# Rank-ordered rows of Q from 0/1 products placed at each tile's first rank

## The diff under test

h times a 0/1 matrix gives a tile's rows in rank order, as columns, which ScalarE places in `acc` at the tile's first rank. The 0/1 matrix is made from `node_rank`, each node's place behind its tile's first rank; the last hop's spread product brings it as one more column, which ScalarE copies out in every hop. P is made first, 14 batches, with the placing in the same batches; Q is made afterwards, 15 batches, from `acc`. Q's biases move to a row of ones beside the edge attributes. Q's three parts are made by ScalarE and VectorE in turn, with two buffers. `acc` is cleared by ScalarE after Q's products, no longer by GpSimd. The convolution's gathers wait for P as before.

```diff
@@ products: sync engine @@
-            sp.dma_start(node_dram.rearrange("r o -> o r"), acc[FEAT:FEAT + 1, :]).then_inc(node_stored, 16)
...
-                sp.dma_start(h_table_v[:, a:z1, :], h[:, a:z1, :]).then_inc(table_ready, 8 * NBATCH)
...
+            for b in range(NBATCH):
+                sp.wait_ge(p_kept, b + (CREDIT + 1))
+                sp.dma_start(src_table_v[:, b * BATCH:(b + 1) * BATCH, :], rows_out[b % 2]).then_inc(p_stored[b % 2], 16)
+            for b in range(RBATCH):
+                sp.wait_ge(q_kept, b + (CREDIT + 1))
+                sp.dma_start(rank_v[:, b * BATCH:(b + 1) * BATCH, :, :], parts_out[b % 2]).then_inc(q_stored[b % 2], 16)
@@ gpsimd @@
-            nc.gpsimd.memset(acc[0:FEAT, :], 0.0).then_inc(acc_zero, 1)
...
-                for m in range(BATCH):
-                    gather(node_rows_at[:, s, m, :], h_table, node_idx[:, s, m:m + 1], node_rows[s][m])
...
-            pool.wait_ge(p_stored, 16 * (CREDIT + NBATCH))
+            for n in range(2):
+                pool.wait_ge(p_stored[n], 16 * (CREDIT + NBATCH // 2))
@@ scalar @@
             def keep_batch(n, k, s):
                 act.wait_ge(batch_done, n + (CREDIT + 1))
+                nc.scalar.copy(node_rank[:, bass.ds(k * BATCH, BATCH)], ps_b[s][:, :, FEAT + 1])
                 nc.scalar.copy(h[:, bass.ds(k * BATCH, BATCH), :], ps_b[s][:, :, 0:FEAT]).then_inc(batch_kept, 1)
...
+            def copy_nodes(b, s):
                 act.wait_ge(p_turned, b + (CREDIT + 1))
+                act.wait_ge(p_done, b + (CREDIT - 1))
+                nc.scalar.copy(turned[s][0:FEAT, :, :], ps_a[0][0:FEAT, :, :]).then_inc(p_copied, 1)
+
+            def place_ranks(b):
+                windows = window_ranks(ACT_ENGINE, b, range(BATCH))
+                act.wait_ge(hot_summed, b * 2 + 1)
+                for m, rank in windows:
+                    if m == BY_BANK:
+                        act.wait_ge(hot_summed, b * 2 + 2)
+                    ins = nc.scalar.copy(acc[0:FEAT, bass.ds(rank, P)], ps_a[1][0:FEAT, m, :])
+                    if m in (BY_BANK - 1, BATCH - 1):
+                        ins.then_inc(ranks_placed, 1)
...
+            def first_part(b, s):
+                act.wait_ge(q_done, b + 1)
+                act.wait_ge(q_stored[s], (b - s) * 8 + 16 * CREDIT)
+                nc.scalar.copy(parts_out[s][:, :, 0, :], ps_b[s]).then_inc(part0_made, 1)
+
+            def second_part(b, s):
+                act.wait_ge(rest_made, b + 1)
+                nc.scalar.copy(parts_out[s][:, :, 1, :], rest[s]).then_inc(part1_made, 1)
+
+            def clear_ranks(b):
+                nc.scalar.copy(acc[0:FEAT, b * BP:(b + 1) * BP], zeros).then_inc(acc_cleared, 1)
@@ tensor @@
-                    mm = pe.matmul(ps_b[s][:, m, 0:FEAT], spread[s][:, m, :], turned[s][:, m, 0:FEAT], start=True, stop=True)
+                    mm = pe.matmul(ps_b[s][:, m, 0:FEAT + 2], spread[s][:, m, :], turned[s][:, m, 0:FEAT + 2], start=True, stop=True)
...
             def turn_nodes(b):
...
+                    mm = pe.transpose(ps_a[0][0:FEAT, m, :], h[:, b * BATCH + m, :], ident[:, :])
                 mm.then_inc(p_turned, 1)
 
+            def sum_ranks(b):
+                pe.wait_ge(hot_ready, b + 1)
                 for m in range(BATCH):
+                    if b and m in (0, BY_BANK):
+                        pe.wait_ge(ranks_placed, b * 2 - (1 if m == 0 else 0))
+                    mm = pe.matmul(ps_a[1][0:FEAT, m, :], h[:, b * BATCH + m, :], hot[b % 2][:, m, :], start=True, stop=True)
+                    if m in (BY_BANK - 1, BATCH - 1):
+                        mm.then_inc(hot_summed, 1)
+
+            def project_nodes(b):
+                pe.wait_ge(p_copied, b + 1)
+                pe.wait_ge(p_kept, b + (CREDIT - 1))
+                for m in range(BATCH):
+                    mm = pe.matmul(ps_b[b % 2][:, m, :], turned[b % 2][0:FEAT, m, :], w_src[:, :], start=True, stop=True)
+                mm.then_inc(p_done, 1)
+
+            def project_ranks(b):
+                if b >= 2:
+                    pe.wait_ge(rest_made, b - 1)
+                for m in range(BATCH):
+                    at = (b * BATCH + m) * P
+                    mm = pe.matmul(ps_b[b % 2][:, m, :], acc[0:FEAT, at:at + P], w_dst[:, :], start=True, stop=True)
+                mm.then_inc(q_done, 1)
...
+            for b in range(NBATCH + 1):
+                if b < NBATCH:
+                    turn_nodes(b)
+                if b:
+                    project_nodes(b - 1)
+                if b < NBATCH:
+                    sum_ranks(b)
@@ vector @@
+            def make_hot(b):
+                if b >= 2:
+                    dve.wait_ge(hot_summed, (b - 1) * 2)
+                for m in range(BATCH):
+                    k = b * BATCH + m
+                    ins = v.tensor_scalar(hot[b % 2][:, m, :], iota[:, :], node_rank[:, k:k + 1], None, ALU.is_equal)
+                ins.then_inc(hot_ready, 1)
 
             def keep_products(b):
+                dve.wait_ge(p_done, b + (CREDIT + 1))
+                dve.wait_ge(p_stored[b % 2], b // 2 * 16 + 16 * CREDIT)
+                v.tensor_copy(rows_out[b % 2], ps_b[b % 2]).then_inc(p_kept, 1)
...
+            def take_rest(b):
+                dve.wait_ge(part0_made, b + 1)
+                v.tensor_tensor(rest[b % 2], ps_b[b % 2], parts_out[b % 2][:, :, 0, :], ALU.subtract).then_inc(rest_made, 1)
+
+            def third_part(b):
+                dve.wait_ge(part1_made, b + 1)
+                s = b % 2
+                v.tensor_tensor(parts_out[s][:, :, 2, :], rest[s], parts_out[s][:, :, 1, :], ALU.subtract).then_inc(q_kept, 1)
```

More of the change, by code:

```diff
@@ L38 @@
 EARLY = 2
+BY_BANK = 4
 EPS = 1e-5
@@ L110, in build @@
         small_i = sb("small_i", [P, 2], I32)
-        node_f = sb("node_f", [P, RT])
-        node_i = sb("node_i", [P, RT], I32)
-        node_idx = sb("node_idx", [P, 2, BATCH], I32)
+        node_rank = sb("node_rank", [P, NT])
         w_src = sb("w_src", [FEAT, F2])
-        w_dst = sb("w_dst", [FEAT + 1, F2])
+        w_dst = sb("w_dst", [FEAT, F2])
         w_edge = sb("w_edge", [P, F2])
@@ L130, in build @@
         rows_out = [batch_of(scratch, 2), batch_of(scratch, 3)]
-        p_stage = batch_of(scratch, 3)
+        hot = [batch_of(pick[:, :, :, :].rearrange("p q j c -> p (q j c)"), n) for n in range(2)]
         squares = [flat[:, 0:(NT // 2) * FEAT].rearrange("p (k f) -> p k f", f=FEAT),
                    scratch[:, 0:(NT // 2) * FEAT].rearrange("p (k f) -> p k f", f=FEAT)]
-        node_rows_at = first_dst[:, 0:2 * BATCH * FEAT].rearrange("p (s m f) -> p s m f", s=2, m=BATCH)
-        parts_out = first_dst[:, 2 * BATCH * FEAT:2 * BATCH * FEAT + 3 * BP // 2].bitcast(BF16).rearrange(
-            "p (m n c) -> p m n c", m=BATCH, n=3)
+        zeros = first_dst[0:FEAT, 0:BP]
+        parts_out = [a.bitcast(BF16).rearrange("p (m n c) -> p m n c", m=BATCH, n=3)
+                     for a in (first_dst[:, BP:BP + 3 * BP // 2], scratch[:, 0:3 * BP // 2])]
         Q_WIN = 2 * GROUP * 3 * F2 // 2
-        rest = w[:, Q_WIN:Q_WIN + BP].rearrange("p (m c) -> p m c", m=BATCH)
+        rest = [w[:, Q_WIN:Q_WIN + BP].rearrange("p (m c) -> p m c", m=BATCH), batch_of(scratch, 2)]
         G1 = GROUP * P
@@ L145, in build @@
         pick_t = scratch[:, 4 * G1:5 * G1].bitcast(BF16).rearrange("p (s j c) -> p s j c", s=2, j=GROUP)
-        rows = first_dst[:, 2 * BATCH * FEAT + 3 * BP // 2:2 * BATCH * FEAT + 3 * BP // 2 + G1].bitcast(BF16).rearrange(
+        rows = first_dst[:, BP + 3 * BP // 2:BP + 3 * BP // 2 + G1].bitcast(BF16).rearrange(
             "p (s e) -> p s e", s=2)
@@ L231, in build @@
         residual_done = sem("residual_done")
[L232 to L236, removed]
+        hot_ready = sem("hot_ready")
+        hot_summed = sem("hot_summed")
+        ranks_placed = sem("ranks_placed")
         squares_ready = sem("squares_ready")
@@ L239, in build @@
         x_added = sem("x_added")
-        q_turned = sem("q_turned")
-        q_copied = sem("q_copied")
         q_done = sem("q_done")
         q_kept = sem("q_kept")
-        q_stored = sem("q_stored")
+        q_stored = [sem(f"q_stored_{s}") for s in range(2)]
         f_staged = sem("f_staged")
@@ L253, in build @@
         p_kept = sem("p_kept")
-        p_stored = sem("p_stored")
-        split_steps = sem("split_steps")
+        p_stored = [sem(f"p_stored_{s}") for s in range(2)]
+        part0_made = sem("part0_made")
+        rest_made = sem("rest_made")
+        part1_made = sem("part1_made")
+        acc_cleared = sem("acc_cleared")
         group_loaded = [sem(f"group_loaded_{s}") for s in range(2)]
@@ L275, in build @@
         src_table_v = src_table.rearrange("(k p) f -> p k f", p=P)
[L276 removed]
+        rank_v = dst_by_rank.rearrange("(j p) (n f) -> p j n f", p=P, n=3)
         block = ctx.enter_context(nc.Block())
@@ L353, in _ @@
                                  h[:, bass.ds(b * BATCH, BATCH), :]).then_inc(table_ready, 16)
```

(110 more changed lines are left out.)

20 lines of the change are left out of this document (2 added, 18 removed).

## The program it belongs to

```python
h = relu(layernorm(x))
for _ in range(3):
    h = segment_sum(h[src] * edge_weight[:, None], dst)
x = x + h
h = relu(layernorm(x))
z = concatenate([h[dst], h[src], edge_attr])          # 64 + 64 + 32
msg = sigmoid(z @ Wf + bf) * softplus(z @ Ws + bs)
out = x + relu((segment_sum(msg, dst) + h) @ Wm + bm)
```

## The kernel as it stood

| what | value |
|---|---|
| time, median of 3 (lowest to highest) | 16410.32 us (16392.08 to 16414.51) |
| profiled execution: time, span | 16401.09 us, 16399.3 us |
| GpSimd busy | 12204.5 us, 74% of the span |
| TensorE matmul busy | 9607.3 us, 59% |
| VectorE busy | 7362.6 us, 45% |
| ScalarE busy | 5515.8 us, 34% |
| chain that ended last, by engine | POOL 67%, issue 25%, DVE 2%, POOL's queue 2%, PE 2%, DMA 1% |
| gathers of the hops (line 430) | 9375, 956 ns each |
| gathers of the convolution (line 430) | 3125, 972 ns each |
| mean granted TensorE clock | 0.591 of full speed |

### Profiler output for the unedited kernel

One profiled execution on the slowest core, in us unless ns is written; L12 is line 12 of the kernel. 1 busy time (PEld: TensorE's weight loads), 2 busy tenths in 40 slices (PEclk: granted clock), 3 DMA queues, 4 the chain that ended last, 5 costly groups with the idle time before them and its releaser, 6 DMA issues.

```text
span 16399.3 us, 246263 instructions
## 1 busy us (share of the span) xinstructions
PE 9607.3 (59%) x42773; PEld 5533.6 (34%) x42773; DVE 7362.6 (45%) x18685; ACT 5515.8 (34%) x16598; POOL 12204.5 (74%) x12870
## 2 busy tenths in 40 slices
PE   4555555555555555555555555555566776767777
PEld 2222222223222222222322222222245666656666
DVE  4333333333333333333333333333346777777776
ACT  2333333333333333333333333333324444444443
POOL 6777777776777777777677777777767777777776
PEclk5555555555555555555555555555558888888888
DMA  2111111111111111111111111111126666666665
GB/s 58 26 26 26 26 26 26 26 26 29 26 26 26 26 26 26 26 26 26 29 26 26 26 26 26 26 26 26 26 71 172 167 168 167 169 166 168 167 168 129
DMA packets 1072889, 1028.00 MB, mean 63 GB/s; under 512 B 352686, under 2 KB 848334, under 8 KB 1071948
## 3 DMA queue, kind: packets, MB, share of 16 engines
q0 software_dynamic: 403424, 516.30, 15.4%
q1 hardware_dynamic: 668720, 504.52, 11.0%
q10 hardware_dynamic: 416, 4.43, 0.1%
HBM read 987.28 MB, written 36.87 MB: 62 GB/s over the span
## 4 chain that ended last, share of the span: by engine, by line
POOL 67%; issue 25%; DVE 2%; POOLq 2%; PE 2%; DMA 1%; DVEq 1%; SPq 0%; ACT 0%; ACTq 0%
POOL gathered L430 67%; DMA gathered<-src_table,idx 1%; PE psum L720 1%; DVE acc L947 1%; DVE psum L1041 1%; POOLq L436 0%; POOLq L451 0%; POOLq L435 0%; POOL first_dst L430 0%; DVEq L934 0%; POOLq L437 0%; DVE scratch L1050 0%; DVE scratch L1063 0%; SPq L312 0%; PE psum L712 0%
## 5 line engine op out<-in xcount | busy, mean ns | idle before, releaser
L430 POOL DMA_INDIRECT gathered<-h_table,idx x9375 | 8966.6, 956 | 2956.4 <-issue 2889.5
L705 PE MATMUL psum<-pick,msg 128*65 128x128 f32 x18750 | 6402.2, 444 | 5444.4 <-ACT msg L562 5245.6
L947 DVE TENSOR_TENSOR acc<-acc,psum 65x128 f32 (+1 forms) x12500 | 3532.9, 283 | 6663.2 <-PE psum L705 5334.2
L562 ACT ACTIVATE msg<-gathered,w 128x64 f32<-128x64 f32 x9375 | 3264.9, 348 | 8093.6 <-DMA gathered<-h_table,idx 8093.5
L705 PEld LDWEIGHTS psum<-pick,msg 128*65 128x65 f32 x18750 | 2757.8, 208 | 9088.4 <-issue 7238.1
L430 POOL DMA_INDIRECT gathered<-src_table,idx x3125 | 3038.6, 972 | 954.4 <-issue 932.5
L929 DVE TENSOR_TENSOR pick<-psum,rel 128x640 f32<-128x640 f32 x2500 | 2055.1, 822 | 1262.1 <-issue 1261.3
L784 PE MATMUL psum<-w,scratch 128*128 128x128 bf16 x9375 | 1217.6, 247 | 1176.3 <-DVEq L1056 1153.0
L786 PE MATMUL psum<-w_edge,attr 128*128 128x128 f32 x6250 | 1659.2, 354 | 0.0
L784 PEld LDWEIGHTS psum<-w,scratch 128*128 128x128 bf16 x9375 | 872.6, 113 | 1391.9 <-DVEq L1056 1289.6
L786 PEld LDWEIGHTS psum<-w_edge,attr 128*128 128x128 f32 x6250 | 1178.0, 235 | 0.0
(11 more groups left out here) (125 smaller groups left out, 2182.7 us busy)
## 6 DMA issues: line engine op xcount, KB each, us to landing
w<-dst_by_rank SPq DMA_DIRECT2D x3125, 96.0 KB
gathered<-h_table,idx POOLq DMA_INDIRECT x9375
first_dst<-rel_rows SPq DMA_DIRECT2D x625, 160.0 KB
gathered<-src_table,idx POOLq DMA_INDIRECT x3125
attr<-attr_t SPq DMA_DIRECT2D x625, 80.0 KB
dst_by_rank<-first_dst SPq DMA_DIRECT2D x15, 672.0 KB, 3.2
h_table<-h SPq DMA_DIRECT2D x42, 224.0 KB
h_table<-h SPq DMA_DIRECT2D x4, 1568.0 KB
```

The lines of the kernel that those rows point to most:

```text
L430: pool.indirect_dma_start(out=out_ap, out_offset=None, in_=table, in_offset=bass.IndirectOffsetOnAxis(ap=index, axis=0)).then_inc(done, 16)
L562: nc.scalar.activation(msg[:, q % SLOTS, j, 0:FEAT], gathered[:, k, 0:FEAT], ACT.Copy, scale=w[:, bass.ds(t + j, 1)]).then_inc(slot_free, 1)
L705: pe.matmul(ps_sums[q % SLOTS][0:FEAT + 1, j, :], msg[:, q % SLOTS, j, :], pick[:, q, j, :], start=True, stop=True).then_inc(sums_ready, 1)
L947: v.tensor_tensor(to, to, ps_sum[j][0:height], ALU.add).then_inc(sums_added, 1)
```

## Timing with the edit

Change in run time: -0.64%.

| | before | after |
|---|---|---|
| median (lowest to highest) | 16412.42 us (16392.08 to 16416.29, 4 runs) | 16300.18 us (16281.1 to 16317.0, 4 runs) |
| profiled execution, span | 16399.3 us | 16315.2 us |

The kernel after is faster by 112 us; the ratio is 0.9936 (95% interval 0.9922 to 0.9951). That is more than twice the forecast gain of about 44 us, and outside the range.

What follows compares the result with a forecast made beforehand. Between hops and convolution the rank gathers were taken to bound, then GpSimd's gather stream sets the end. First edge sum 47 us earlier plus 4 us of gathers ahead, about 51, less 8 in the hops: 16368 us, range 16343 to 16408.

Steps and rivals of the forecast that it cites:

- forecast gain of about 44 us: Whole kernel: predicted 16368 us, where the kernel before measured 16412.42 us; faster by over 0.2% was given 0.60.
- the pace of the convolution's gathers: Convolution: gathers 1.26 to 1.28 us apart with no wait for data, taken from the kernel before.
- The stage: Between the hops and the convolution: removing 105 rank gathers brings the first edge sum near 12280, 47 us earlier.
- three wide copies on ScalarE: Q's 15 batches: bound by these copies, each a little over 0.90 us, 3.3 us a batch, 50 us.
- The last store and the first loads: After Q's batches, before the first edge sum: about 20 us.
- P, made first and alone: After the layer norm: 14 batches at 4.4 us, TensorE mostly fast, plus a slow start of 8 us, ending near 12210.
- The cost of the hops' small copy: Hops: one more ScalarE copy in each of 42 batches, on the chain, about 0.2 us each, 8 us lost.
- the start of the convolution's gathers sets the end: Convolution: gathers run evenly from 12300.3 to 16290; their earlier start alone suggests 95 us, but about 51 are won.
- their 25 slots: Convolution: gathers start at P's end, fill 25 slots, then stall until the first edge sum; 21 were done ahead before.
- head start: Convolution: 25 gathers done ahead of the first edge sum against 21 before, 4 us more gained.

## Looking back

### Why the prediction was wrong

**The main cause of the measured gain was not in the forecast at all.** It took the time of the hops and the pace of the convolution's gathers as given, because no line of the change runs inside those loops. GpSimd bounds the kernel with 12,500 gathers, one behind the other, and after the change one gather keeps it busy 944 ns instead of 956 in the third hop, 945 instead of 956 in the convolution (median), 951 in the first hop, 955 in the second. The forecast put this change at nothing. In the profiled pair this is 54.5 us of the hops (13.8, 3.5 and 37.2 us), and in the convolution some 3100 gathers x 12 ns of pitch = 37 us: about 91 us of the 112 by which the two traces differ apart from their tails. What left with the change and goes with the difference is the loop that copied node numbers on GpSimd (15 copies, 128 x 7 int32, 0.19 us each, between the third hop and the convolution). In the kernel before, with the rank gathers, the clearing of the sums, these copies and the table store taken out of the changed stage, the hops and the convolution run at the changed kernel's pace; with the copies in their loop put back alone it takes 16345.49 us, with the clearing put back instead 16260.69 us and with the table store instead 16257.86 us, on the same chip. That is 85 us for 2.8 us of work. With the copies came back their waits and a wait for them in TensorE's list, so that the copies alone are the cause is not shown. They were not put back into the changed kernel itself either; 105 gathers put back into that kernel leave the steps of its pace as they are.

How fifteen copies at 12,100 us reach gathers that were issued from 68 us on is open. The shape belongs to the program, since it came back in later sessions, on other chips, and in variants; no run tells whether something outlives an execution or lies in how GpSimd's code is placed. Placement alone would not do: the second and the third hop are two passes of one loop on GpSimd (`with pool.Fori(1, HOPS) as hop`), over the same gathers, and the step from 955 to 944 ns lies between these passes. Nor does the profile's instruction queue tell the two shapes apart: 320 packets with the copies back and 320 with the clearing back. The Trainium skill, "GPSIMD Engine Reference", section "When to use GPSIMD", says that a pair of GpSimd's own cores generates the descriptors of a DMA issued through it; the trace agrees in that each gather is 0.94 to 0.96 us of busy GpSimd, and does not show which of its cores. The Trainium skill, "Advanced Engine Details and Errata", section "Sequencer Memory", lists a 16 KB instruction cache for these cores, which would be one place for such an effect; no run here shows it.

**The stage gained 17 us to the first edge sum, not 47.** The forecast's step that failed had Q's 15 batches bound by three wide copies on ScalarE, 3.3 us a batch, 50 us in all. From the first product of Q to the last third part it took 94.6 us (12147.1 to 12241.7 us). Timeline of TensorE and of VectorE at these two points:

```profile
12147.09 3.39 PE L753 MATMUL psum<-w_dst,acc 64*128 64x128 f32 x28 [1.18 <-DVE scratch L1015]
```

```profile
12240.63 1.09 DVE L1033 TENSOR_TENSOR first_dst<-w,first_dst 128x896 bf16<-128x896 f32 x1 [0.43 <-ACT first_dst L593]
```

The copies are as long as forecast (0.91 to 0.94 us; three in a row take 2.6 us, so 3.3 was high), but each batch also holds a wait of about 4 us, mostly for a store: ScalarE's next first part waits for the buffer of two batches ago, the second part of the batch in hand stands behind it, and VectorE's third part and the next store behind that. Two buffers, one batch at a time. With ScalarE and VectorE finishing each batch before they begin the next, a batch takes 3.9 us instead of 6.5 and the first edge sum comes 34.9 us sooner. The last store and the first loads took 15.6 us, where about 20 were forecast. Of the 17.4 us, 3.9 lie ahead of the end of the layer norm, where the forecast expected no gain. The fault was to add up an engine's busy time and not to follow the order in which its waits stand.

**P, made first and alone, was right.** Batches at 4.4 us and mostly the higher clock were forecast; 4.3 us were measured, with the fourteen passes of a batch in 1.82 us, the faster of the two rates seen before. Timeline of TensorE in P:

```profile
12096.64 0.95 PE L726 MATMUL psum<-ident,h 128*64 128x128 f32 x7
12097.52 1.82 PE L744 MATMUL psum<-w_src,scratch 64*128 64x128 f32 x14
12099.28 1.74 PE L735 MATMUL psum<-pick,h 128*64 128x128 f32 x14
12100.95 0.95 PE L726 MATMUL psum<-ident,h 128*64 128x128 f32 x7
```

From the end of the layer norm to the first product of Q it took 64.5 us, where about 71 were forecast; the pauses for gathers were gone, and TensorE went over to the fast rate in the second batch (granted clock 0.57 from 12080 to 12090 us, 1.00 from there to 12147).

**The cost of the hops' small copy was put at 8 us and is 1.7 us at the two borders between hops.** Each of the 42 batches that bring the sums back into node order got one more ScalarE copy. It takes 0.17 us, as forecast, but from a hop's last gather to the next hop's first it is 71.90 and 72.13 us instead of 71.17 and 71.21. The forecast added up 42 copies as if each delayed the chain; ScalarE sat idle before each of the first hop's 14, waiting for the product (27.3 us in all).

**That the start of the convolution's gathers sets the end holds only up to their 25 slots, as the forecast went on to say.** These gathers began 149.4 us earlier, and stood still for 78 us until the first edge sum gave slots back; 25 were ahead of it instead of 21. With 105 gathers put back into the changed kernel, the span was 1.3 us longer than in a profile of the changed kernel at the same pace, on another chip. At equal pace of the gathers and an equal tail the change is worth about 20 us by an estimate from the profiled pair: 17.4 us of the stage and about 4 us of head start, less 1.7 us in the hops. That the whole gain was larger than forecast, though the stage gained less than half of what was forecast, is the work of the gathers' pace, not of any term of the forecast; what it lacked was any doubt about the pace of untouched instructions on the engine that bounds the kernel.

### What to carry to other kernels

Where one engine issues thousands of like instructions and bounds the kernel, compare their mean and their pitch stretch by stretch before any gain is credited to the change: 12 ns on 6,250 of them were more here than the stage that was rebuilt. Look at the whole kernel when small odd jobs (here a loop of integer copies) come to or leave an engine that spends its time on gathers; one kernel showed the effect, and its mechanism is open. Where two engines hand parts of a batch to each other through two buffers, try to put a batch's remaining parts ahead of the next batch's wait for a buffer: here that took a batch from 6.5 to 3.9 us.

### What the runs showed of the hardware that was not expected

- The mean time of a GpSimd gather is constant to a few ns within a hop and changes at the hops' borders: 951, 955, 944 ns in the three hops of one execution, and in about the same steps in all six stepped kernels. The second and third hop are two passes of one loop over the same gathers.
- Fifteen int32 copies of 0.19 us on GpSimd in a loop with its waits, once per execution, went with 955 instead of 944 ns per gather in a hop that runs ahead of them.
- The pitch has a further offset of about 3 ns, up to 38 us of the whole: 1.260 and 1.263 us for the unchanged kernel in two sessions, and the same step between two stepped kernels on one chip. What sets it is open.
- TensorE's last products, some 40 us, ran mostly at 2.4 GHz in some executions (tail of 96.5 to 97.2 us) and at 1.2 in others (124.3 to 124.6 us), for kernels with the same tail. The ten times of the unchanged kernel on one chip lie in two bunches, 16418 to 16426 and 16448 to 16456 us, which fits these 28 us; only one of the ten was profiled (16426 us, a tail of 97.2 us).
